# Attention weights loaded in 32 pieces, each issued when one more tile of x has landed

## The edit

The six weight loads become 32 of 512 KB of float32 each. POOL issues each of the first 16 (v, then k) when one more tile of x has landed, tiles 0 to 15. Then it begins the gate sums, and ahead of each of the first eight it waits for one of tiles 16 to 23 and issues two more pieces (q, rkv, rq, rout). The waits for weights count all pieces of a matrix.

```diff
@@ pe_ln @@
-                e.wait_ge(wk_in, 16)
+                e.wait_ge(wk_in, 16 * 8)
...
-                e.wait_ge(wv_in, 16)
+                e.wait_ge(wv_in, 16 * 8)
...
-                e.wait_ge(wq2_in, 16)
+                e.wait_ge(wq2_in, 16 * 8)
...
-                e.wait_ge(wrq_in, 16)
+                e.wait_ge(wrq_in, 16 * 2)
@@ -658,23 +658,42 @@
         e.memset(rkz[:, :, :, :], 0.0)
         e.memset(rvz[:, :, :, :], 0.0).then_inc(zero_ready, 1)
         w3 = qkv_w.rearrange("(c p) n -> p c n", p=128)
-        for c in (2, 1, 0):
-            e.dma_start(out=Wqkv[:, :, 1024 * c:1024 * c + 1024],
-                        in_=w3[:, :, 1024 * c:1024 * c + 1024]
-                        ).then_inc((wq2_in, wk_in, wv_in)[c], 16)
-        e.dma_start(out=rkvw[:, :, :], in_=rkv_w.rearrange(
-            "(c p) n -> p c n", p=128)).then_inc(wq_in, 16)
-        e.dma_start(out=Wrout[:, :, :], in_=rout_w.rearrange(
-            "(c p) n -> p c n", p=128)).then_inc(wq_in, 16)
-        e.dma_start(out=Wrq[:, :, :], in_=rq_w.rearrange(
-            "(c p) n -> p c n", p=128)).then_inc(wrq_in, 16)
-
-
+        rkv3 = rkv_w.rearrange("(c p) n -> p c n", p=128)
+        rout3 = rout_w.rearrange("(c p) n -> p c n", p=128)
+        rq3 = rq_w.rearrange("(c p) n -> p c n", p=128)
+
+        def x_landed(j):
+            e.wait_ge(x_in[j % NXB], 16 * (j // NXB + 1))
+
+        def w_piece(n):
+            if n < 24:
+                c = (2, 1, 0)[n // 8]
+                sl = slice(1024 * c, 1024 * c + 1024)
+                e.dma_start(out=Wqkv[:, n % 8, sl], in_=w3[:, n % 8, sl]
+                            ).then_inc((wq2_in, wk_in, wv_in)[c], 16)
+            elif n < 28:
+                sl = slice(2 * (n - 24), 2 * (n - 24) + 2)
+                e.dma_start(out=rkvw[:, sl, :], in_=rkv3[:, sl, :]
+                            ).then_inc(wq_in, 16)
+            elif n < 30:
+                sl = slice(4 * (n - 28), 4 * (n - 28) + 4)
+                e.dma_start(out=Wrq[:, sl, :], in_=rq3[:, sl, :]
+                            ).then_inc(wrq_in, 16)
+            else:
+                e.dma_start(out=Wrout[:, n - 30, :], in_=rout3[:, n - 30, :]
+                            ).then_inc(wq_in, 16)
+
+        for p in range(16):
+            x_landed(p)
+            w_piece(p)
         e.wait_ge(const_in, 16 * 10)
-        e.wait_ge(wv_in, 16)
+        e.wait_ge(wv_in, 16 * 8)
         n = 0
         for r in range(10):
             if r < 8:
+                x_landed(16 + r)
+                w_piece(16 + 2 * r)
+                w_piece(17 + 2 * r)
                 row, dst = Wqkv[:, r, 2048:3072], Wvg[:, r, :]
             else:
                 row, dst = (vb, routb)[r - 8][:, :], (bvg, rbg)[r - 8][:, :]
@@ -693,10 +712,10 @@
                                 in1=wtmp[:, :, w:2 * w],
                                 op=Alu.add).then_inc(gd_step, 1)
                 n += 1
-        e.wait_ge(wk_in, 16)
-        e.wait_ge(wq2_in, 16)
-        e.wait_ge(wrq_in, 16)
-        e.wait_ge(wq_in, 16 * 2)
+        e.wait_ge(wk_in, 16 * 8)
+        e.wait_ge(wq2_in, 16 * 8)
+        e.wait_ge(wrq_in, 16 * 2)
+        e.wait_ge(wq_in, 16 * 6)
 
 
 
```

## What the kernel has to compute

```python
def reference(x, ...):                    # x: [4, 4096, 1024] float32
    xn = layernorm(x)
    return x + attn(xn) + ffn(xn)

def attn(x):
    q, k, v = split(x @ qkv_w + qkv_b)    # 16 heads of 64
    local = windowed_attention(q, k, v)   # window 128
    pooled = x.reshape(B, 64, 64, D).mean(axis=2)
    rq = x @ rq_w + rq_b                  # 4 latent heads
    rk, rv = split(pooled @ rkv_w + rkv_b)
    remote = latent_attention(rq, rk, rv) @ rout_w + rout_b
    gate = sigmoid(local @ gl_w + remote @ gr_w)
    return (gate * local + (1 - gate) * remote) @ out_w + out_b

def ffn(x):                               # activations to int8, weights to -1, 0, 1
    return bitlinear(silu(bitlinear(x, w_gate)) * bitlinear(x, w_up), w_down)
```

## The kernel as it stood

| what | value |
|---|---|
| time, median of 3 runs | 1270.73 us (1269.53 to 1271.72) |
| profiled execution, its own time | 1276.39 us |
| profiled execution, span of the slowest core | 1274.4 us (cores 1256.8 to 1274.4) |
| TensorE busy | 1080.7 us, 85% |
| VectorE busy | 686.6 us, 54% |
| ScalarE busy | 589.9 us, 46% |
| POOL busy | 180.2 us, 14% |
| layer-norm stage | ends at about 166 us |
| DMA busy share, 60 to 80 us / 140 to 160 us | 1.06 / 0.25 |

### Its profile

How to read it: one execution, slowest core, us unless ns; L and a number is a source line. 1 busy time by engine, 2 the same in 40 slices (tenths; PEclk the granted TensorE clock), 3 DMA queues, 4 the chain that set the end, 5 groups by cost and what they waited for, 6 DMA issues and landing times.

```text
span 1274.4 us, 23361 instructions; the slowest of 8 cores (1256.8 to 1274.4 us)
## 1 busy us (share of the span) xinstructions
PE 1080.7 (85%) x8196; PEld 599.5 (47%) x8196; DVE 686.6 (54%) x1365; ACT 589.9 (46%) x961; POOL 180.2 (14%) x165
## 2 busy tenths in 40 slices
PE   0505868888888888855989999999999999999997
PEld 0303546676666676632434444444444444444443
DVE  3566767777888777772767533423343324323321
ACT  0828547767777676454888612321232112221300
POOL 1088001121121121120000000000000000000011
PEclk9856879999999999977999999999999999999999
DMA  9997479787886876446997531222022221221074
GB/s 196 198 263 200 136 166 256 242 246 216 255 260 197 252 242 209 156 141 204 264 289 237 99 59 42 65 60 75 27 73 50 75 40 53 66 66 34 34 139 109
DMA packets 122451, 190.86 MB, mean 150 GB/s; under 512 B 74080, under 2 KB 76384, under 8 KB 122336
## 3 DMA queue, kind: packets, MB, share of 16 engines
q1 hardware_dynamic: 111216, 162.10, 45.7%
q0 software_dynamic: 11120, 27.27, 9.1%
HBM read 162.07 MB, written 20.97 MB: 144 GB/s over the span
## 4 chain that ended last, share of the span: by engine, by line
PE 68%; DVE 10%; DMA 9%; issue 5%; ACT 3%; SPq 3%; DVEq 0%; POOLq 0%; ACTq 0%; PEldq 0%; POOL 0%; PEld 0%
PE psum L1663 14%; PE psum L1665 14%; PE psum L1677 9%; PE psum L1680 9%; PE psum L303 7%; PE psum L1019 5%; PE psum L311 4%; DMA slab<-wg_l 3%; DMA xb<-x_own 3%; SPq L420 2%; DMA slab<-wu_l 2%; PE psum L901 1%; ACT slab L1531 1%; PE psum L326 1%; DVE psum L1079 1%
## 5 line engine op out<-in xcount | busy, mean ns | idle before, releaser
L1663 PE MATMUL psum<-WG,XQ 128*128 128x512 fp8e4 x1024 | 389.2, 380 | 13.0 <-DVE H L1596 12.6
L1665 PE MATMUL psum<-WU,XQ 128*128 128x512 fp8e4 x1024 | 389.1, 380 | 0.0
L1596 DVE SCALAR_TENSOR_TENSOR H<-psum,usc,sg_sb 128x512 f32<-128x512 f32 x128 | 96.0, 750 | 305.1 <-ACT sg_sb L1539 304.7
L1539 ACT ACTIVATE sg_sb<-psum,gsc 128x512 f32<-128x512 f32 x128 | 87.3, 682 | 367.9 <-PE psum L1663 367.8
L1677 PE MATMUL psum<-WD,xh 128*128 128x512 fp8e4 x512 | 194.0, 379 | 0.0
L1680 PE MATMUL psum<-WD,xh 128*128 128x512 fp8e4 x512 | 194.0, 379 | 0.0
L1663 PEld LDWEIGHTS psum<-WG,XQ 128*128 128x128 bf16 x1024 | 100.3, 98 | 139.4 <-issue 21.0
L303 PE MATMUL psum<-XN,Wqkv 128*128 128x128 bf16 x2112 | 133.6, 223 | 27.4 <-DVE lsf L1247 25.8
L1665 PEld LDWEIGHTS psum<-WU,XQ 128*128 128x128 bf16 x1024 | 100.3, 98 | 119.6 <-issue 1.1
L303 PEld LDWEIGHTS psum<-XN,Wqkv 128*128 128x128 bf16 x2112 | 124.9, 100 | 31.0 <-issue 31.0
L1601 DVE TENSOR_REDUCE hmax<-H 128x1 f32<-128x512 f32 x128 | 87.7, 685 | 13.6 <-DVE H L1596 0.5
(11 more groups left out here) (196 smaller groups left out, 1417.0 us busy)
## 6 DMA issues: line engine op xcount, KB each, us to landing
slabA<-wd_l SPq DMA_DIRECT2D x36, 512.0 KB, 6.9
slab<-wu_l SPq DMA_DIRECT2D x28, 512.0 KB, 6.6
slab<-wg_l SPq DMA_DIRECT2D x24, 512.0 KB, 7.2
slabA<-wu_l SPq DMA_DIRECT2D x23, 512.0 KB, 8.9
slabA<-wg_l SPq DMA_DIRECT2D x21, 512.0 KB, 8.0
slabB<-wd_l SPq DMA_DIRECT2D x19, 512.0 KB, 7.2
xb<-x_own SPq DMA_DIRECT2D x16, 512.0 KB, 29.1
xb<-x_other SPq DMA_DIRECT2D x16, 512.0 KB, 8.8
```

Of the source, the lines that this page charges most:

```text
L1539: e.activation(out=sg_sb[:, i % 2, :], in_=pb[i % 2][:, :], func=AFT.Silu, scale=gsc[:, t:t + 1]).then_inc(silu_ready, 1)
L1596: e.scalar_tensor_tensor(out=hp, in0=pb[2 + i % 2][:, :], scalar=usc[:, t:t + 1], in1=sg_sb[:, i % 2, :], op0=Alu.mult, op1=Alu.mult).then ...
L1663: gi = e.matmul(bg[:, :], XQ[:, t % 4, kk, :], WG[:, nt, kk, :], start=(kk == 0), stop=(kk == 7))
L1665: ui = e.matmul(bu[:, :], XQ[:, t % 4, kk, :], WU[:, nt, kk, :], start=(kk == 0), stop=(kk == 7))
```

## On the chip

Run time went down by 1.1%.

The changed kernel takes 1257.55 us (median of 4 runs, 1255.24 to 1258.84) against 1270.55 us, a ratio of 0.9893 with a 95% interval of 0.9877 to 0.9909: 13.0 us faster. Measured again later beside other versions it took 1263.19 us against 1275.1 us, 11.9 us faster (0.9907, 0.9876 to 0.9938). All medians, ratios and differences here leave out three slow executions, of 1370 to 1402 us, in which one die ran at a lower granted clock (0.84 to 0.86).

The account below looks back on a forecast made before the run. The prediction took transfers to set the pace for most of the layer-norm stage. It summed 18 us of ScalarE idle plus 5 for the first tiles, less some 3 for a fuller second half: 20 us, so 1251 us, range 1240 to 1265.

Parts of the forecast that it names:

- The main cause: Layer-norm stage: 12 or 13 of 32 weight pieces, instead of more than half, go ahead of the thirteenth tile of x.
- Thirteen tiles, twelve pieces, constants and a start: 54 us: Layer-norm stage: 22, 22, 5 and 5 us bring the thirteenth tile of x to about 54 us in place of 76.
- 18 us of ScalarE's idle time, and 5 us for the first tiles: Layer-norm stage: about 18 us of ScalarE's idle from 61.0 to 79.6 us is usable, plus 5 for sooner first tiles.
- The waits for stores stay, a fuller second half costs 3 us: Layer-norm stage: ScalarE's 10 us of waits for stores of xqt probably stay; a fuller second half takes some 3 us.
- POOL's gate sums have over 20 us to spare: Layer-norm stage: POOL's gate sums take 66 us, start some 5 us later or at the same time, with over 20 spare.
- What comes behind the stage only moves forward: After the layer-norm stage: everything later only moves forward; no size was given.

Follow-up runs that it names:

- the sums ending at 128.3 us: Against the change, gate sums begin after pieces 0 to 8 and three pieces go out ahead of each row; 1260.2 us, 0.9868 of the kernel before.

## Afterwards

### Why the prediction was right in kind and too large

The forecast was 1251 us, 19.5 us faster, from weights that no longer go ahead of the thirteenth tile of x. Measured were 1257.55 us, 13.0 us faster, in the range of 1240 to 1265 us. The layer-norm stage ended 19 us sooner, where 20 were forecast, but only because two errors of about 5 and 7 us cancel, which is luck; and of the 19 us the kernel kept 13. A group here is four tiles (the first is five) that are normalised together; it opens with a square root on ScalarE.

**The main cause held.** The thirteenth tile of x is late by as much time as the weights take ahead of it, because the DMA engines have no room to spare: from 10 to 100 us of the kernel before their busy share is 1.03 to 1.06. Up to that tile the weights took 46.2 us of the engines before and 15.4 us after, all else 30.1 and 31.1 us; the tile moved from 76.6 to 48.8 us. With the pieces kept and the waits for x taken away, the tile was back at 72.7 us and the kernel at 0.9988 of before. With the waits kept and the loads whole again, the kernel was 0.9829 of before, and 0.9884 in a second measurement. With two pieces for each tile it was 0.9956; there 31.2 us of weights still went ahead of the tile, and the waits for stores stayed long as well (13.1 us). So the waits for x carry the gain, and small pieces are not needed for it.

**Thirteen tiles, twelve pieces, constants and a start: 54 us.** It was 48.8. The prediction counted twelve pieces at 1.8 us, 22 us; only 2.37 MB had landed, nine pieces, in 15.4 us. Twelve had been issued by then, since each waits for its tile and lands later still.

**18 us of ScalarE's idle time, and 5 us for the first tiles.** The first term was right: before, ScalarE sat idle for 18.5 us ahead of the third group, and after it does not. The second was too small: the second group already opens at 34.0 us in place of 43.9, 9.8 us sooner. So the lead at the third group was 28.5 us where 23 were counted.

**The waits for stores stay, a fuller second half costs 3 us.** The waits grew from 11.1 to 13.8 us, 2.7 us, which alone used up the 3 us. They matter more than it looked: issuing the later pieces sooner brought these waits to 22.4 us, and whole loads in step with x, of which little moved there, brought them to 5.3 (between the third and the fourth opening the weights had 25.4% of the engines, in the change 49.9%). With the whole loads the thirteenth tile came at 60.4 us, 11.6 us later than in the change, and the fourth group opened at 81.7 us just the same.

**POOL's gate sums have over 20 us to spare.** This is the step that failed inside the stage. They began at 68.0 us instead of 64.7, as forecast, but each of eight rows is now longer by the issue of two pieces, and they took 76 us, not 66. They ended at 143.8 us while the stage itself had moved to 147.5: almost nothing to spare, and on three cores POOL ended the stage. Worse, they now lie beside the last two groups, where VectorE's operations on four numbers per partition took up to 2.59 us instead of 0.16. That cost 6.6 of the 7 us that were lost there. With the sums ending at 128.3 us the last four openings again came in 33.6 us and not in 37.8, and the stage ended 7.7 us behind the last of them and not 11.1. The lead that was counted too small and this loss nearly cancel: the stage ended 19 us sooner on the mean of the cores.

**What comes behind the stage only moves forward.** This step failed as well, and how much of the 6 us between 19 and 13 it holds differs between two executions. In the second measurement the stage ended 17.5 us sooner on the mean of the cores, the feed-forward stage began 13.0 us sooner, and the cores ended 13.3 us sooner: the attention stage gave back 4.5 us. In the first it gave back 2.3 us (its 418.3 us became 420.6), the cores ended 18.5 us sooner, and the gap to 13.0 us comes from the profile of the kernel before, an execution 5.8 us slower than its median. The slowest core is not the reason: over the executions of the second measurement the mean of all cores fell by 13.5 us. There is one profile of the kernel before; the seven profiles of the other versions, the change among them, have 419.8 to 423.5 us for that stage, so its 418.3 us may also be low by chance.

Of the 2.3 and 4.5 us the first of the 16 attention tiles holds 1.7 and 1.3, and the traces point at the clock. In the last group TensorE waited 3.8 us while POOL's sums held VectorE up, and its granted clock fell from 1.00 (2.4 GHz) to 0.50 (1.2 GHz) before the stage's end, where before the change it was 1.00 to the end. In the 100 us behind the end the granted clock is 0.93 on the mean before and 0.90 in both profiles of the change. With the sums ended at 128.3 us it is 0.92, and the first tile is 0.6 us later than before the change. No run changed the clock alone, so this is an argument from four traces. What makes the later tiles late stays open: with the sums ended sooner the last tile was still 2.2 us later.

### What to carry to other kernels

Where the DMA engines are full, the bytes issued ahead of a transfer that somebody waits for decide when it lands; hold back the loads that are needed late by a wait on the ones that are needed early, whether in small pieces or whole: both gained here. Then look at what else becomes last: the stores and the side work of another engine had slack only because the stage was late. Compare the time at the end of the stage with the time of the whole kernel, and do not promise the whole of the former.

### What the runs showed of the hardware

With a backlog of weights the queue of casting loads (float32 to bf16) takes the larger part of the engines: in the first 60 us of the version that issued all pieces at the start it had 60.2% of the engines' time and x, constants and stores 38.4% (DMA queues, 0 to 60 us):

```profile
q0 software_dynamic: 2961, 5.41, 60.2%
q1 hardware_dynamic: 3314, 6.91, 38.4%
```

The Trainium skill, "DMA: Bandwidth & Descriptors", section "Queues, rings and completion order", has each engine take turns between the queues that hold work, a packet at a time. No run here shows the turns. The traces agree in that a queue kept full slows the other (39.3% for x, constants and stores before, 63.7% once the weights are held back), and the packet counts above are nearer to each other than the times: a packet of the casting loads took 1.8 times as long.

VectorE's small operations stood still while POOL multiplied: 2.59 us in place of 0.16, ending at 126.27 us where POOL's ended at 126.24, and 2.22 us from 137.54 us, beside a multiply of POOL from 137.39 to 139.73. A BATCH_NORM_STATS2 of 512 columns at 131.49 us, inside a third multiply (130.51 to 132.87), took its usual 0.67 us. The Trainium skill, "SBUF — State Buffer", section "SBUF: two separate sides", says that a pair of ports is shared by VectorE and GpSimd (POOL) as an exclusive lock: the operation that starts first has it for its whole length, and on VectorE's side it is taken by operations with two inputs in SBUF or in a two-port mode. By that rule a short operation can wait for the whole of a long one, and the second case agrees. In the first VectorE's operation is recorded 0.4 us ahead of POOL's multiply, while POOL was issuing two loads, so who came first is not shown there.

SyncE issued slowly in the same stretch: the issue of a constant of 1 KB took 8.47 us before and 6.29 us after, while another of 1 KB took 2.95 and 0.61 us. Its next load of x behind the constants began at 38.3 us before and at 26.9 us after. What holds an issue up is not shown.
